# Expert weights streamed through a ring on eight cores: the first gate block moved into the gating, and the second attention's operands laid out by head group

### What is the reference?

```python
x = x + tanh(g_xattn[0]) * attention(layernorm(x), ctx)          # 16 heads of 32, 722 keys
x = x + tanh(g_ffn[0]) * bitlinear_ffn(layernorm(x))
x = x + tanh(g_xattn[1]) * adaptive_attention(layernorm(x), ctx) # a temperature for each head
x = x + tanh(g_ffn[1]) * expert_choice(layernorm(x))

def expert_choice(x):                     # 100 rows of 512, 8 experts of 2048, k = 24
    affinity = softmax(einsum('bsd,ed->bse', x, gate_w)).transpose(0, 2, 1)
    gating, idx = top_k(affinity, k)
    x_in = x[bidx, idx]
    h = silu(einsum('bekd,eid->beki', x_in, w_gate)) * einsum('bekd,eid->beki', x_in, w_up)
    x_e = einsum('beki,edi->bekd', h, w_down)
    return zeros_like(x).at[bidx, idx].add(gating[..., None] * x_e)
```

### What was edited?

Second attention: keys, values and queries of one head group lie beside each other, so that the memory of slot 21 holds groups 0 and 1 alone, that of the first single place groups 1 and 2, and that of slot 22 groups 2 and 3. Their transfers wait for four, six and eight rounds of values instead of for eight rounds of scores, eight of scores (first single place) and eight of sums.

Gating: the rows are turned before they are normalised. The gating weights get their mean over the width subtracted beforehand (a small product and two vector instructions in the trunk), so the logits need only a scale, which the exponential takes. The first gate piece is multiplied with all 100 raw rows and a row of ones, two blocks before and two after the turning of the affinities, in place of matmuls that only kept TensorE busy. The chosen and normalised rows of that product are taken later by one small product. The rows of expert 0 are gathered first, those of the other experts partly after the second up product.

```diff
         expert_pieces(19, 20, own_slots=False, one_by_one=True)
-        sp.wait_ge(T1.turned_mm, DC * ROUNDS)
+        sp.wait_ge(T1.values_mm, (DC - 2) * ROUNDS)
+        expert_pieces(20, 21, own_slots=False)
+        sp.wait_ge(T1.values_mm, (DC - 1) * ROUNDS)
         S.load_expert_piece(sp, ONCE[0])
-        expert_pieces(20, 21, own_slots=False)
+        sp.wait_ge(T1.values_mm, DC * ROUNDS)
+        expert_pieces(21, 22, own_slots=False)
         sp.wait_ge(T1.pv_mm, DC * ROUNDS)
         S.load_expert_piece(sp, ONCE[1])
-        expert_pieces(21, 22, own_slots=False)
         sp.wait_ge(T1.y_mm, 1)
...
         pe.wait_ge(first_exp, NH)
+        pe.wait_ge(S.gw_in, 16)
+        nc.tensor.matmul(gate_sums[:, 0:DC * NE], S.ones[:], S.gwT[:].rearrange("p c e -> p (c e)"), start=True, stop=True)
         T1.transpose_tops(tops1)
         unit(LAST_VALUES, 9)
         pe.wait_ge(mlp_ready, 1)
...
+
+        link(nc.vector.tensor_reduce(S.ffn_small[:, 0:NE], gate_sums[:, 0:DC * NE].rearrange("p (c e) -> p e c", c=DC), axis=AX, op=ALU.add))
+        nc.vector.scalar_tensor_tensor(out=S.gwT[:], in0=S.ffn_small[:, 0:NE].unsqueeze(1).broadcast_to([P, DC, NE]), scalar=-1.0 / D, in1=S.gwT[:],
+                                       op0=ALU.mult, op1=ALU.add)
...
+        nc.gpsimd.memset(xT[:, :, NQ:ROWS], 1.0).then_inc(pool_own, 1)
+
+        pool.wait_ge(top_ready, 1)
+        nc.gpsimd.tensor_scalar(of_norm[0:NQ, 0:NQ], S.ident[0:NQ, 0:NQ], norm.rstd, None, ALU.mult).then_inc(pool_own, 1)
+        nc.gpsimd.tensor_scalar(of_norm[0:NQ, NQ:ROWS], norm.mean_var[:, 0:1], norm.rstd, -1.0, ALU.mult, ALU.mult).then_inc(pool_own, 1)
+
+        pool.wait_ge(gather_mm, 3)
...
-        keep_busy(nc, S, rb, 10)
-        pe.wait_ge(xs_ready, 1)
+        keep_busy(nc, S, rb, 5)
+        pe.wait_ge(S.x_ready, 1)
         for c in range(DC):
-            last = nc.tensor.transpose(rb[:, c * NQ:(c + 1) * NQ], xs[0:NQ, c * P:(c + 1) * P], S.ident[0:NQ, 0:NQ])
+            last = nc.tensor.transpose(rb[:, c * NQ:(c + 1) * NQ], S.X[0:NQ, c * P:(c + 1) * P], S.ident[0:NQ, 0:NQ])
         last.then_inc(xT_mm, 1)
-        keep_busy(nc, S, ob, 1)
+        keep_busy(nc, S, ob, 2)
         pe.wait_ge(xT_ready, 1)
-        pe.wait_ge(gw_in, 16)
         for c in range(DC):
-            last = nc.tensor.matmul(yb[0:NQ, 0:NE], xT[:, c, :], gwT[:, c, :], start=(c == 0), stop=(c == DC - 1))
+            last = nc.tensor.matmul(yb[0:NQ, 0:NE], xT[:, c, 0:NQ], gwT[:, c, :], start=(c == 0), stop=(c == DC - 1))
         last.then_inc(logit_mm, 1)
-        keep_busy(nc, S, ob, 4)
+
+        def first_gate(chunks):
+
+            for c in chunks:
+                last = nc.tensor.matmul(gu[0:ROWS, 0, :], xT[:, c, :], S.expert_place(0)[:, c * BANK:(c + 1) * BANK], start=(c == 0), stop=(c == DC - 1))
+            return last
+
+        pe.wait_ge(*S.expert_piece_in(0))
+        pe.wait_ge(pool_own, 7)
+        first_gate(range(2))
         pe.wait_ge(aff_ready, 1)
-        nc.tensor.transpose(rb[0:NE, 0:NQ], aff[0:NQ, :], S.ident[0:NQ, 0:NQ]).then_inc(affT_mm, 1)
-        keep_busy(nc, S, ob, 9)
+        nc.tensor.transpose(rb[0:NE, 0:NQ], aff[0:NQ, :], S.ident[0:NQ, 0:NQ]).then_inc(small_turned, 1)
+        first_gate(range(2, DC)).then_inc(w_used, 1)
         pe.wait_ge(mask_ready, 1)
-        nc.tensor.transpose(yb[0:NQ, 0:NE], maskT, S.ident[0:NE, 0:NE]).then_inc(mask_mm, 1)
+        nc.tensor.transpose(yb[0:NQ, 0:NE], maskT, S.ident[0:NE, 0:NE]).then_inc(small_turned, 1)
         pe.wait_ge(mask_out, 1)
-        pe.wait_ge(pool_own, 3)
         nc.tensor.matmul(rb[0:NQ, 0:NE], upto[0:NQ, :], mask[0:NQ, :], start=True, stop=True).then_inc(rank_mm, 1)
         keep_busy(nc, S, ob, 2)
 
+        def gather(chunks, experts, place):
+
+            for c in chunks:
+                last = nc.tensor.matmul(place(c), xs[0:NQ, c * P:(c + 1) * P], hot[0:NQ, experts].rearrange("q e s -> q (e s)"), start=True, stop=True)
+            last.then_inc(gather_mm, 1)
+
         pe.wait_ge(hot_ready, 1)
-        for c in range(DC):
-            last = nc.tensor.matmul(gu[:, c // 2, (c % 2) * NE * CAP:(c % 2 + 1) * NE * CAP], xs[0:NQ, c * P:(c + 1) * P],
-                                    hot[0:NQ].rearrange("q e s -> q (e s)"), start=True, stop=True)
-            if c % 2 == 1:
-                last.then_inc(gather_mm, 1)
+        gather(range(DC), FIRST, lambda c: yb[:, NE + c * CAP:NE + (c + 1) * CAP])
+        pe.wait_ge(hot_ready, 2)
+        gather(range(2), OTHERS, lambda c: fb[:, 0, c * REST:(c + 1) * REST])
...
-            if g >= 3:
+            if g == 3:
+                pe.wait_ge(early_out, 1)
+            elif g > 3:
                 if (g - 3) % 2:
                     pe.wait_ge(up_out, (g - 3) // 2 + 1)
                 else:
-                    pe.wait_ge(gate_out, (g - 3) // 2 + 1)
+                    pe.wait_ge(gate_out, (g - 3) // 2)
             product(n, gu[:, g % 3, :], lambda t: xe[:, t, p // PAIRS, :], True, True)
 
         def turn(p):
 
-            pe.wait_ge(gate_out, p + 1)
-            if p >= 2:
+            if p == 0:
+                pe.wait_ge(early_out, 2)
+            else:
+                pe.wait_ge(gate_out, p)
+            if p < 2:
+                pe.wait_ge((xe_low, xe_up)[p], 1)
+            else:
                 pe.wait_ge(h_ready, p - 1)
             for k in range(2):
                 if k == 1:
                     pe.wait_ge(up_out, p + 1)
+                if p == 0 and k == 0:
+                    for t in range(4):
+                        nc.tensor.matmul(fb[:, 0, t * CAP:(t + 1) * CAP], early_rows[:, t * P:(t + 1) * P], choice_of_first, start=True, stop=True)
+                    continue
...
-        pe.wait_ge(xe_low, 1)
-        pe.wait_ge(xe_up, 1)
+        pe.wait_ge(xe_first, 1)
         pe.wait_ge(zeros_done, 1)
         for n, (matrix, p) in enumerate(ORDER):
             if matrix == "down":
                 down(n)
                 if p == NPAIRS - LAST_DOWNS:
                     turn(NPAIRS - 1)
-            else:
+            elif n > 0:
                 gate_or_up(n)
+                if (matrix, p) == ("up", 1):
+                    gather(range(2, DC), OTHERS, lambda c: fb[:, 1, (c - 2) * REST:(c - 1) * REST])
+                    pe.wait_ge(pool_own, 9)
+                    nc.tensor.matmul(rb[0:ROWS, 0:CAP], of_norm[0:NQ, :], hot[0:NQ, 0, :], start=True, stop=True).then_inc(gather_mm, 1)
+                    turn(0)
                 if (matrix, p) == ("up", SCATTER_AT):
                     scatter_rows()
                 if (matrix, p) == ("gate", NPAIRS - 1):
                     combine(NE - 2)
-                if matrix == "gate" and p >= 1:
-                    if p == 1:
-                        pe.wait_ge(pool_own, 6)
+                if matrix == "gate" and p >= 2:
...
-        act.wait_ge(xT_mm, 1)
-        nc.scalar.copy(xT, rb[:, 0:DC * NQ].rearrange("p (c q) -> p c q", c=DC)).then_inc(xT_ready, 1)
         act.wait_ge(top_ready, 1)
-        nc.scalar.activation(exps[0:NQ, :], yb[0:NQ, 0:NE], ACT.Exp, bias=neg_top[0:NQ, :], accum_out=total[0:NQ, :]).then_inc(exp_done, 1)
+        nc.scalar.activation(exps[0:NQ, :], yb[0:NQ, 0:NE], ACT.Exp, bias=neg_top[0:NQ, :], scale=norm.rstd, accum_out=total[0:NQ, :]).then_inc(exp_done, 1)
         table_of(ACT.Silu, 3)
-        act.wait_ge(gather_mm, 1)
-        nc.scalar.copy(xe[:, 0:2, :, 0:CAP], gu[:, 0, 0:2 * NE * CAP].rearrange("p (c e s) -> p c e s", c=2, e=NE)).then_inc(xe_low, 1)
+        act.wait_ge(w_used, 1)
+        act.wait_ge(rank_mm, 1)
+        nc.scalar.copy(early_rows, gu[0:ROWS, 0, :]).then_inc(early_out, 1)
+        act.wait_ge(gather_mm, 2)
+        nc.scalar.copy(xe[:, 0:2, OTHERS, 0:CAP], fb[:, 0, 0:2 * REST].rearrange("p (c e s) -> p c e s", c=2, e=NE - 1)).then_inc(xe_low, 1)
...
-        norm.normalise(dve, link, xs[0:NQ, :]).then_inc(xs_ready, 1)
+        dve.wait_ge(xT_mm, 1)
+        nc.vector.tensor_copy(xT[:, :, 0:NQ], rb[:, 0:DC * NQ].rearrange("p (c q) -> p c q", c=DC)).then_inc(xT_ready, 1)
+        norm.invert(dve, link)
 
         dve.wait_ge(logit_mm, 1)
-        nc.vector.tensor_reduce(neg_top[0:NQ, :], yb[0:NQ, 0:NE], axis=AX, op=ALU.max, negate=True).then_inc(top_ready, 1)
+        link(nc.vector.tensor_reduce(neg_top[0:NQ, :], yb[0:NQ, 0:NE], axis=AX, op=ALU.max, negate=True))
+        nc.vector.tensor_scalar(neg_top[0:NQ, :], neg_top[0:NQ, :], norm.rstd, None, ALU.mult).then_inc(top_ready, 1)
+        link(norm.scaled(xs[0:NQ, :]))
         dve.wait_ge(exp_done, 1)
         link(nc.vector.reciprocal(total[0:NQ, :], total[0:NQ, :]))
         nc.vector.tensor_scalar(aff[0:NQ, :], exps[0:NQ, :], total[0:NQ, :], None, ALU.mult).then_inc(aff_ready, 1)
 
-        dve.wait_ge(affT_mm, 1)
-        link(nc.vector.tensor_copy(work, rb[0:NE, 0:NQ]))
+        dve.wait_ge(small_turned, 1)
+        of_tokens = rb[0:NE, 0:NQ]
         for k in range(CAP // 8):
-            link(nc.vector.max(best[:, 8 * k:8 * k + 8], work))
```

(36 more changed lines are left out.)

### What did one profiled run look like?

One profiled execution on the slowest core, in us unless ns is written; L12 is line 12 of the kernel. 1 busy time (PEld: TensorE's weight loads), 2 busy tenths in 40 slices (PEclk: granted clock), 3 DMA queues, 4 the chain that ended last, 5 costly groups with the idle time before them and its releaser, 6 DMA issues.

```text
span 433.9 us, 7231 instructions; the slowest of 8 cores (430.4 to 433.9 us)
## 1 busy us (share of the span) xinstructions
PE 333.0 (77%) x3039; PEld 177.2 (41%) x3039; DVE 190.1 (44%) x337; ACT 134.5 (31%) x219; POOL 24.8 (6%) x45
## 2 busy tenths in 40 slices
PE   1999989979986997988999567557467465756554
PEld 1997658856655656655433111111111111111121
DVE  2545889886768964644644222111121111121221
ACT  4456766983854873441111010000000000000000
POOL 2000003730000000010000000000000000000000
PEclk9989999999999566998999856656865966585586
DMA  7998346564999985379999999999999999999992
GB/s 187 274 345 315 125 174 220 175 216 193 310 282 350 321 324 161 134 247 334 291 316 338 342 332 350 344 341 347 319 338 343 338 350 341 338 347 328 341 351 72
DMA packets 20474, 124.66 MB, mean 287 GB/s; under 512 B 3110, under 2 KB 4470, under 8 KB 5850
## 3 DMA queue, kind: packets, MB, share of 16 engines
q1 hardware_dynamic: 20442, 124.20, 85.0%
HBM read 123.99 MB, written 0.20 MB: 286 GB/s over the span
## 4 chain that ended last, share of the span: by engine, by line
DMA 49%; PE 37%; DVE 7%; ACT 4%; issue 2%; SPq 0%; DVEq 0%
DMA ring<-in_moe_down 23%; DMA ring<-in_moe_up 15%; DMA ring<-in_moe_gate 8%; PE all_big L567 7%; PE all_big L591 4%; PE all_big L1260 4%; PE all_big L716 3%; PE all_big L261 2%; PE all_big L561 2%; PE all_big L332 2%; PE all_big L143 2%; PE all_big L283 2%; DMA ring<-in_ctx 2%; ACT work L270 1%; DMA ring<-in_ffn 1%
## 5 line engine op out<-in xcount | busy, mean ns | idle before, releaser
L1260 PE MATMUL all_big<-ring,xe 128*32 128x512 f32 x496 | 87.3, 784 | 37.8 <-DMA ring<-in_moe_gate 23.5
L1435 DVE STREAM_TRANSPOSE once<-all_big 128x512 f32<-128x512 f32 x32 | 22.9, 716 | 116.5 <-PE all_big L1260 116.5
L1373 ACT ACTIVATE sg<-all_big 128x96 f32<-128x96 f32 x32 | 8.0, 250 | 173.9 <-PE all_big L1283 173.9
L1260 PE MATMUL all_big<-ring,xs 128*32 128x512 f32 x224 | 38.1, 756 | 29.0 <-DMA ring<-in_moe_down 29.0
L1260 PEld LDWEIGHTS all_big<-ring,xe 128*32 128x32 f32 x496 | 13.7, 124 | 75.0 <-issue 56.4
L1441 DVE STREAM_TRANSPOSE once<-all_big 128x512 f32<-128x512 f32 x32 | 22.9, 716 | 46.7 <-PE all_big L1260 46.7
L567 PE MATMUL all_big<-w,ctxT 128*128 128x512 f32 (+1 forms) x132 | 35.1, 413 | 0.1
L1283 PEld LDWEIGHTS all_big<-once,both 128*32 128x32 f32 x512 | 18.3, 139 | 29.3 <-issue 28.0
L1260 PEld LDWEIGHTS all_big<-ring,xs 128*32 128x32 f32 x224 | 6.3, 119 | 58.4 <-issue 38.3
L567 PEld LDWEIGHTS all_big<-w,ctxT 128*128 128x128 f32 (+1 forms) x132 | 24.1, 188 | 9.2 <-issue 3.7
L591 PE MATMUL all_big<-ctxT,w 128*128 128x362 f32 x96 | 19.5, 376 | 9.0 <-ACT ctxT L761 9.0
(11 more groups left out here) (217 smaller groups left out, 428.1 us busy)
## 6 DMA issues: line engine op xcount, KB each, us to landing
ring<-in_moe_gate SPq DMA_DIRECT2D x31, 1024.0 KB, 32.3
ring<-in_moe_up SPq DMA_DIRECT2D x31, 1024.0 KB, 32.7
ring<-in_moe_down SPq DMA_DIRECT2D x31, 1024.0 KB, 32.7
ring<-in_ffn SPq DMA_DIRECT2D x12, 1024.0 KB, 7.7
ring<-in_kv SPq DMA_DIRECT2D x3, 1024.0 KB, 13.5
ring<-in_wq SPq DMA_DIRECT2D x2, 1024.0 KB, 10.9
ring<-in_wo SPq DMA_DIRECT2D x2, 1024.0 KB, 12.4
ring<-in_ctx SPq DMA_DIRECT2D x4, 361.0 KB, 7.7
```

The lines of the kernel that those rows point to most:

```text
L1260: last = nc.tensor.matmul(bank[t * ST:(t + 1) * ST, :], operand(t), w[:, t * BANK:(t + 1) * BANK], start=start, stop=stop)
L1435: nc.vector.transpose(parts[:, 2 * (p % 2), :], gu[:, 2 * p % 3, :]).then_inc(gate_out, 1)
```

### How long did it take before?

| what | value |
|---|---|
| measured time, median of 3 | 434.76 us |
| profiled execution | 435.6 us, span of its slowest core 433.9 us |
| spans of the eight cores | 430.4 to 433.9 us |
| PE busy | 333.0 us, 77% |
| DVE busy, ACT busy | 190.1 us, 134.5 us |
| DMA moved | 124.66 MB, mean 287 GB/s |
| DMA on the chain that ended last | 49% of the span |
| transfers of the first placements, issued at | 163.50, 169.44, 176.01, 184.24, 184.61, 186.94, 187.31, 189.59, 189.96 us |
| first transfers of the second turn, issued at | 204.29, 207.74, 208.60, 209.81 us |
| values of rounds 4, 6 and 8 of the second attention multiplied by | about 174.7, 179.5, 186.2 us |
| gating: logits, mask turned, first expert product, from | 193.77, 199.37, 203.10 us |

### Did it help?

The kernel now needs 0.72% less time.

The changed kernel took 431.75 us (median of 7 executions, 430.20 to 432.19) against 434.76 us for the kernel before (median of 7, 433.06 to 438.38). The ratio is 0.9928, with a 95% interval of 0.9901 to 0.9955: faster by 0.7%, or 3.1 us. The 432.31 us are the median of the 20 executions of the kernel before that ran in the faster of the chip's two states; two more took 446.95 and 448.12 us, in the slow state, and are left out of every ratio here.

What follows compares the result with a forecast made beforehand. The prediction took the weight stream to bound the time from the attention to the end. Pauses falling from 7.3 to 3.8 us save 3.5 us, giving 431.2 us, range 428.5 to 434.3.

Steps and rivals of the forecast that it cites:

- The mechanism: From the attention to the end, the weight stream sets the time; only what leaves its pauses counts, 3.5 us saved.
- The sum: Pauses before: 6.4 us in the attention, 0.9 us around the first reuse of a slot; together 7.3 us.
- The pauses, after: A 1.8 us pause from 186.2 us, and 2 us more where the next slot waits for the fourth product.
- The saving of 3.5 us: Pauses of the weight stream before minus those after: 7.3 - 3.8 = 3.5 us.
- A step that was read wrongly: In the attention, slot 21 free at round four, 174.7 us; the next piece issued at round six, about 179.5 us.
- the attention's part: The pause in the attention falls from 6.4 to 1.8 us through earlier issues of the pieces.
- a new pause: After the first slot's refill, the next slot waits for the fourth product, put at 203.3 us: 2 us of pause.
- only serves these issues: The gating gets some 2 us shorter, which only serves the issues of the weight pieces.
- The forecast of how it could fail: TensorE's clock halves during full-height first gate products, delaying the fourth product; end near 437 us; chance of slower 0.03.

Runs made afterwards that it cites:

- a second trace: The kernel before, unchanged, run and traced again on a third chip beside the new gating with late reuse: ratio 0.9990 (0.9970 to 1.0010).
- the one on the second chip: The kernel after, unchanged, run on a second chip against the kernel before: 429.70 against 432.31 us, ratio 0.9921 (0.9888 to 0.9954).

### Why was the prediction right, and where its steps were off?

**What was said and what came.** 431.2 us was forecast, 3.6 us less than before, with a range of 428.5 to 434.3; measured were 431.75 us, 3.0 us less. The mechanism was: the stream of 1 MB weight pieces sets the time to the end, the bytes stay the same, so the change is worth exactly what it takes out of the stream's pauses. That the stream sets the time held. That the pauses alone give the gain did not hold for the parts of the change, as told below; that it came out for the whole (3.1 us of pauses, 3.0 us of time) is in part luck.

**The main cause.** The weight pieces pass through a ring of 24 slots and two single places; the last first placement is the issue of the piece that fills the last free place. The main cause of the gain is the early reuse of the first slot: the gate product done during the gating frees it 6.7 us after the last first placement, instead of 13.4 to 14.3 us after it, so SyncE can issue the next piece before the queue of transfers has run dry. Taking that one effect out of the complete kernel, by letting the first reuse wait for the fourth product, raised the ratio to the kernel before from 0.9921 to 0.9978, which is 2.5 us of the 3.4 us (0.79%) that the change gained on that chip; the intervals of the two ratios just touch, and the means of the executions, 431.3 and 428.9 us, are 2.4 us apart. From the last first placement to the end the eight cores took 241.6 us in the mean without the early reuse and 239.2 with it, in one trace each. Taking it out of a kernel with only the new gating raised the ratio from 0.9938 to 0.9986, 2.1 us, measured on two chips, and left nothing measurable.

**The pauses, before.** The sum took 7.3 us of pauses from the slowest core: 6.4 us in the attention and 0.9 us at the first reuse. Over all eight cores the trace has 6.3 and 0.9 us, and a second trace 6.2 and 0.7. This term held.

**The pauses, after.** Forecast were 1.8 us in the attention and 2 us between the first and the second reuse, 3.8 us together. The trace of the kernel after has 2.7 and 1.4 us, together 4.1, and the one on the second chip 2.5 and 2.6, together 5.1. The saving of 3.5 us thus came out nearly as a sum (7.2 - 4.1 = 3.1 us, on the second chip 2.1), while its terms were off by 0.6 to 0.9 us each, on the first chip in opposite directions: the sum was helped by luck.

**A step that was read wrongly.** The prediction, and the table ahead of it, put the end of the fourth round's values at 174.7 us and of the sixth at 179.5. These are the third and the fifth round. The rows of the kernel before, core 7, for the third to the sixth round (start us, us, engine, line, operation):

```profile
173.52 1.23 PE L283 MATMUL all_big<-work,V 128*32 128x100 f32 x24
176.04 0.72 PE L283 MATMUL all_big<-work,V 128*32 128x100 f32 x24
178.83 0.72 PE L283 MATMUL all_big<-work,V 128*32 128x100 f32 x24
181.30 0.72 PE L283 MATMUL all_big<-work,V 128*32 128x100 f32 x24
```

The right times are 176.8 and 182.0 us. In the kernel after, on core 4, the two pieces were issued at 178.08 and 183.32 us, where the same rounds ended (177.29 + 0.72 = 178.01). The error cost the sum little, because the piece that follows waits for the eighth round in any case: what the stream has done by then only has to be done in time. Where it pauses before that depends on the core as well. Two cores of the kernel after whose previous piece was issued 14.5 and 14.7 us before the last first placement, about as on core 7 before (13.95), paused only 1.5 and 1.3 us in the last 12 us ahead of it (cores 2 and 7; core 3, with 14.8 us, paused 2.3); cores 4 and 5, where it was issued 19.8 and 20.5 us before, paused 3.5 and 3.6 us. The forecast was read from one core.

**What the prediction left unsaid.** It gave the attention's part 4.6 us and charged 2 us of a new pause to the gating, as if the two could be told apart. They can't: of the two parts, the early transfers alone brought nothing (432.27 against 432.31 us, ratio 0.9998, 0.9972 to 1.0024). The pause ahead of the last first placement fell from 6.3 to 3.4 us, and the one behind it grew from 0.9 to 6.0. Until the first slot is used up the stream can't get past the 26 pieces that have places, however early they are issued. With the early reuse the early transfers may count for a little: ratio 0.9921 with both and 0.9938 with the new gating alone. These intervals overlap; the means of the eight cores' spans on that chip are 424.2 and 425.3 us (before: 427.7), which puts the early transfers at about 1 us, not clear of the noise.

**The sentence on the gating.** The prediction said that the gating becomes some 2 us shorter and that this "only serves these issues", that is, pays only by earlier transfers. That held as far as it can be measured: the new gating with a late first reuse took 434.67 against 435.19 us, ratio 0.9986 (0.9959 to 1.0014).

**The forecast of how it could fail.** It was a fall of TensorE's clock to half during the full-height gate products, which would end near 437 us. In the windows of core 4 from 187.5 to 210 us the granted clock is 1.00 throughout. On three of the eight cores (1, 6 and 7) the second reuse came 14.5 us after the last first placement and not 12.9, and there the granted clock fell to 0.73 or 0.83 in windows of 5 and 10 us; a small version of it was there, and the second reuse of these cores was 1.6 us late.

**A cost that had no term.** The mean subtracted from the gating weights adds a product to TensorE in the trunk. At half clock its row is 0.47 us, and on core 4 the stretch from the last projection of values to the small products behind the scores took 6.05 us, against 5.10 before. Over eight cores the stretch has 5.0 and 5.1 us in two traces of before, 5.5 and 5.2 in two of after: too little, and too mixed with the clock, to be called a loss.

**What stays open.** The new gating alone took only about 0.6 us of pauses away (7.2 to 6.6), yet gained 2.7 us. It also moved 18.56 MB where the kernel before moved 18.00 MB, from 12 us ahead of the last first placement to 50 us behind it. At 338 GB/s, the mean from 216 to 404 us of the kernel before, 0.56 MB are 1.7 us. The bytes moved in this stretch follow the gains better than the pauses do: against the kernel before, the two complete kernels moved 0.90 and 1.04 MB more, 2.7 and 3.1 us at that rate, and gained 3.1 and 3.4 us; the complete kernel with the late reuse 0.34 MB more, 1.0 us, and gained 0.9; the new gating with the late reuse 0.01 MB more, and gained 0.6. Only for the early transfers alone do they miss the other way: 0.29 MB less, 0.9 us, and nothing lost. Even from 30 to 50 us behind, with no pause in either, it moved 6.82 MB against 6.58. So a busy share of 1.00 isn't one rate. The two traces come from different chips, and their steady rates differ by under 1% (338 and 341 GB/s); that is too little for the whole difference. Why a queue that never ran dry also goes faster, no run here isolates.

### What carries over to other kernels?

Where a ring of buffers feeds a stream that sets the time, find the moment at which the last free place is filled and the moment at which the first place comes free again: here, filling the places earlier gave nothing while the first reuse stayed where it was. So look for the one piece of work that frees the first buffer, and see whether it can be done before its proper operand is ready, here by multiplying with all rows and choosing among the results later. When the parts of such a change are judged one by one, each has to be measured both with and without the other.

### What did the runs show of the hardware?

While one core pauses, the core beside it goes faster, so a pause is partly made up. With no pauses the mean rate from 216 to 404 us is 338 GB/s for the kernel before, 3.1 us for 1 MB. Right behind pauses a core had far more. Windows of half a microsecond on core 4 of the kernel after, and below it core 5 at the same time; then core 3 of the kernel with only the new layout and waits, and below it core 2:

```profile
186.50:187.00 0.50, 0.30 (x16) 0.30 (x19) 0.50 (x1) 0.48 (x2) 0.00 (x0) 1.00 1.03 426
186.50:187.00 0.50, 0.50 (x8) 0.25 (x2) 0.26 (x1) 0.15 (x1) 0.29 (x2) 1.00 0.80 115
```

```profile
203.00:203.50 0.50, 0.37 (x13) 0.32 (x16) 0.50 (x2) 0.00 (x0) 0.50 (x1) 1.00 1.05 442
203.00:203.50 0.50, 0.50 (x8) 0.13 (x4) 0.31 (x1) 0.20 (x1) 0.00 (x0) 1.00 0.00 0
```

At 426 GB/s 1 MB takes 2.5 us. The eight traces together say which core matters. Take from every core, from 140 to 230 us, the windows of half a microsecond with a DMA share above 0.97. Where its partner in the pairs 0 and 1, 2 and 3, 4 and 5, 6 and 7 moved under 60 GB/s, a core moved 410 GB/s in the mean (466 windows); where the partner moved over 300, 351 (2844 windows). In each trace alone it is 390 to 426 against 345 to 362. For each of the eight cores this partner makes the largest difference of all seven others, 39 to 75 GB/s. This takes the spans of the eight cores to start together, which the traces don't state. In the 14 us behind the last first placement, where all cores of the kernel before have a full queue, the busy engines moved only 314 GB/s in the mean, 3.3 us for 1 MB. This fits the two runs in which the pauses said more than the time: the early transfers alone had 2.2 us more of pauses and lost nothing, and delaying the first reuse in the complete kernel added 3.2 us of pauses (8.3 against 5.1) and cost 2.5 us. The Trainium skill, page "HBM Reference", section "Specifications (TRN2)", says that the two cores of a domain share its bandwidth, and that one streaming alone measures about 425 GB/s and each of two about 358. By that page the 426 GB/s would be a core whose neighbour pauses; the traces agree, with 410 GB/s in the mean beside a pausing partner and 426 and 442 in single windows, and have 338 where both stream without a pause, below the page's second figure.

Between the issue of a piece to an empty queue and its first traffic lie 1.2 to 2.2 us. Read in windows of half a microsecond, the traffic began in the window at 186.0 us for the piece that the kernel before issued at 184.24, and in those at 179.5 and 184.5 us for the pieces that the kernel after issued, on core 4, at 178.08 and 183.32. The Trainium skill, page "DMA: Bandwidth & Descriptors", section "Anatomy of one DMA — SWDGE (gpsimd) path", gives about 2.0 us as the fixed cost of a transfer issued by GpSimd, and puts most of it behind the last byte, at the write receipt. These transfers are issued by SyncE, another path, and for them the traces show 1.2 to 2.2 us ahead of the first byte; how long the receipt behind the last byte takes was not read.
